# Tiles of the second block asked for earlier, residual adds in a row, four gate buffers and mixes ahead of statistics in a fused FFN, attention, FFN kernel

**Profile.** The page is one execution under the profiler, slowest core; times in us unless marked ns, Lnnn a source line. Parts: engine busy times, 40 slices in busy tenths (PEclk is TensorE's granted clock), DMA queues, the critical chain, the costliest instruction groups (busy, mean ns, idle before and its releaser), DMA issues.

```text
span 1446.7 us, 20762 instructions; the slowest of 8 cores (1441.4 to 1446.7 us)
## 1 busy us (share of the span) xinstructions
PE 1417.7 (98%) x6772; PEld 653.9 (45%) x6772; DVE 687.1 (47%) x1287; ACT 524.0 (36%) x852; POOL 374.5 (26%) x450
## 2 busy tenths in 40 slices
PE   7888999999999999999999999999999999999998
PEld 4433444444444444444444444444444444444443
DVE  6488888862300013433533435354566655544442
ACT  2356455544222224231332233333334433333322
POOL 4065555444400000000111111111233333223331
PEclk9999999999999999999999999999999999999999
DMA  9747665537750001443434434553587373344421
GB/s 174 179 120 190 172 159 138 146 82 142 160 93 0 0 1 21 96 118 73 110 91 98 103 89 104 127 139 97 132 199 232 147 196 98 126 139 146 147 102 74
DMA packets 205513, 172.13 MB, mean 119 GB/s; under 512 B 170448, under 2 KB 170448, under 8 KB 205408
## 3 DMA queue, kind: packets, MB, share of 16 engines
q1 hardware_dynamic: 179632, 92.05, 26.6%
q0 software_dynamic: 25312, 78.66, 20.1%
q10 hardware_dynamic: 464, 0.11, 0.0%
HBM read 92.38 MB, written 58.75 MB: 104 GB/s over the span
## 4 chain that ended last, share of the span: by engine, by line
PE 89%; DVE 4%; DMA 3%; POOL 2%; issue 1%; ACT 0%; DVEq 0%; SPq 0%; POOLq 0%; ACTq 0%
PE ps L809 15%; PE ps L828 15%; PE ps L649 14%; PE ps L642 13%; PE ps L636 13%; PE ps L798 8%; PE ps L786 8%; PE ps L773 4%; DMA xs<-x 1%; DMA wr<-wr 1%; DVE bn L871 1%; DVE xr L899 1%; POOL xs L512 1%; DVE xk L899 1%; DVE r L955 0%
## 5 line engine op out<-in xcount | busy, mean ns | idle before, releaser
L828 PE MATMUL ps<-V,pT 128*128 128x512 bf16 x1056 | 233.1, 379 | 0.0
L809 PE MATMUL ps<-K,Q 128*128 128x512 bf16 (+3 forms) x1152 | 233.1, 361 | 0.0
L649 PE MATMUL ps<-wv,relu 128*128 128x512 bf16 x1008 | 227.2, 384 | 4.7 <-ACT relu L1135 2.6
L636 PE MATMUL ps<-xk,wk 128*128 128x512 bf16 x1024 | 226.1, 381 | 5.4 <-ACT r L1142 2.1
L642 PE MATMUL ps<-wr,xr 128*128 128x512 bf16 x1024 | 226.1, 379 | 0.6 <-ACT r L1142 0.6
L1214 ACT ACTIVATE pc<-ps,nmax 128x512 bf16<-128x512 f32 (+1 forms) x144 | 93.7, 652 | 272.8 <-DVE nmax L1023 187.1
L809 PEld LDWEIGHTS ps<-K,Q 128*128 128x128 bf16 x1152 | 110.6, 98 | 122.1
L636 PEld LDWEIGHTS ps<-xk,wk 128*128 128x128 bf16 x1024 | 100.3, 98 | 128.2 <-issue 9.2
L828 PEld LDWEIGHTS ps<-V,pT 128*128 128x128 bf16 x1056 | 102.3, 98 | 120.8
L649 PEld LDWEIGHTS ps<-wv,relu 128*128 128x128 bf16 x1008 | 99.4, 99 | 127.1 <-issue 12.1
L642 PEld LDWEIGHTS ps<-wr,xr 128*128 128x128 bf16 x1024 | 100.2, 98 | 121.6 <-issue 1.1
(11 more groups left out here) (66 smaller groups left out, 1148.2 us busy)
## 6 DMA issues: line engine op xcount, KB each, us to landing
x<-S_x SPq DMA_DIRECT2D x64, 512.0 KB, 4.1
xs<-x SPq DMA_DIRECT2D x32, 512.0 KB, 4.8
S_x<-xs POOLq DMA_DIRECT2D x32, 512.0 KB, 3.3
S_x<-x POOLq DMA_DIRECT2D x32, 512.0 KB, 4.3
out<-x POOLq DMA_DIRECT2D x30, 512.0 KB, 3.6
S_n<-xn POOLq DMA_DIRECT2D x32, 256.0 KB, 5.8
wk<-wk POOLq DMA_DIRECT2D x16, 256.0 KB, 7.4
wr<-wr POOLq DMA_DIRECT2D x16, 256.0 KB, 8.9
```

What stands on the lines that cost most here:

```text
L636: return e.matmul(bank(b), c3(F["wk"], 1024)[:, c, 128 * oc:128 * oc + 128], c3(F["xk"])[:, c, :], start=(c == 0), stop=(c == 7))
L649: t = e.matmul(bank(b + h), c3(F["relu"])[:, c, 128 * m:128 * m + 128], c3(F["wv"], 1024)[:, c, 512 * h:512 * h + 512], start=(c == 0), st ...
L809: t = e.matmul(bank(p)[:, 0:w], q3[:, k, 128 * (i % 4):128 * (i % 4) + 128], K[:, c, k, 0:w], start=(k == 0), stop=(k == 7 and c < len(wid ...
L828: t = e.matmul(bank(p + h), c3(pT[g % RING], 128)[:, j, :], V[:, 4 * c + j, 512 * h:512 * h + 512], start=(a == 0 and j == 0), stop=(a == ...
```

**Starting point.**

| what | value |
|---|---|
| time, median of 3 runs (lowest, highest) | 1452.82 us (1446.47, 1454.04) |
| profiled execution: its own time, span of the slowest core | 1448.23 us, 1446.7 us |
| PE (TensorE) busy | 1417.7 us, 98% of the span |
| DVE (VectorE) busy | 687.1 us, 47% |
| ACT (ScalarE) busy | 524.0 us, 36% |
| POOL (GpSimd) busy | 374.5 us, 26% |
| chain that ended last | PE 89%, DVE 4%, DMA 3%, POOL 2% |

**Task.**

```python
def ffn(x, W_r, W_k, W_v, mu_r, mu_k):
    x_prev = jnp.concatenate([jnp.zeros((B, 1, C), x.dtype), x[:, :-1, :]], axis=1)
    xr = mu_r * x + (1.0 - mu_r) * x_prev
    xk = mu_k * x + (1.0 - mu_k) * x_prev
    r = jax.nn.sigmoid(jnp.einsum('btc,dc->btd', xr, W_r))
    k = jnp.einsum('btc,dc->btd', xk, W_k)
    return r * jnp.einsum('btc,dc->btd', jnp.square(jax.nn.relu(k)), W_v)

x = x + 0.5 * ffn(layernorm(x))
x = x + attention(layernorm(x))      # causal, one head over 1024 features
x = x + 0.5 * ffn(layernorm(x))
```

**Change tried.** SyncE asks for tiles 4 and 5 when the first chunk of wr has landed, and for 6 and 7 when six chunks have. ScalarE normalizes tiles 4 to 6 ahead of block 0's first sigmoid, and in block 1 one tile within the ReLUs and three behind them. GpSimd makes the four residual adds of block 0 in a row, and the first weights are asked for in another order. The buffers of r are four instead of two in the blocks 0 to 3, so a sigmoid there waits for the add four before it. TensorE turns tiles 6 and 7 after three chunks of the third product. VectorE takes all four stats2 of block 0 together, and makes block 2's mixes between and behind the first two gates of block 1, ahead of the stats of tiles 6 and 7 and the rest.

```diff
--- before.py
+++ after.py
@@ -259,7 +259,7 @@
         return xn2_last[t - NT + 4] if t >= NT - 4 else xn2[t % 2]
 
     def r_buf(n, m):
-        return r_first[m - 2] if n == 0 and m >= 2 else ff(n)["r"][m % 2]
+        return r_first[m - 2] if n < 4 and m >= 2 else ff(n)["r"][m % 2]
 
     pr = [nc.alloc_psum_tensor(f"ps{k}", [128, 1024], F32) for k in range(4)]
 
@@ -357,8 +357,8 @@
         e.wait_ge(nrm_done[1], t + 1)
         if t // 4 == 4:
             for m in (2, 3):
-                wait_emptied(e, ("v", 0, m))
-            e.wait_ge(add_done, 4)
+                wait_emptied(e, ("v", 3, m))
+            e.wait_ge(add_done, 16)
         elif t // 4 == 6:
             for k in (22, 23):
                 e.wait_ge(x1_st[k % XS], 16 * (k // XS + 1))
@@ -370,9 +370,12 @@
     def sp_ffn1(e):
         for t in range(4):
             sp_x(e, t)
-        for k in range(6):
+        e.wait_ge(wr_ld[0], 16)
+        for t in (4, 5):
+            sp_x(e, t)
+        for k in range(1, 6):
             e.wait_ge(wr_ld[k], 16)
-        for t in range(4, 8):
+        for t in (6, 7):
             sp_x(e, t)
         for k in range(6):
             e.wait_ge(wv_ld[k], 16)
@@ -531,32 +534,32 @@
         e.memset(half[:], -0.5).then_inc(half_set, 1)
         e.memset(c3(F1["xnf"], W)[:, :, PAD - 1:PAD], 0.0).then_inc(edge_set, 1)
         e.wait_ge(half_set, 1)
-        e.wait_ge(x_ld[0], 16)
-        for k in range(4):
+        for k in range(2):
+            e.wait_ge(x_ld[k], 16)
+        for k in range(2):
             pool_weights(e, "wk", F1["wk"], k, wk_ld[k])
         pool_rstd1(e, 0)
-        for k in range(4, 6):
+        for k in range(2, 4):
             pool_weights(e, "wk", F1["wk"], k, wk_ld[k])
         pool_rstd1(e, 1)
         pool_rstd1(e, 2)
-        for k in range(6, 8):
+        pool_weights(e, "wk", F1["wk"], 4, wk_ld[4])
+        pool_rstd1(e, 3)
+        for k in range(5, 8):
             pool_weights(e, "wk", F1["wk"], k, wk_ld[k])
-        pool_rstd1(e, 3)
         for k in range(8):
             pool_weights(e, "wr", F1["wr"], k, wr_ld[k])
         for k in range(8):
             pool_weights(e, "wv", F1["wv"], k, wv_ld[k])
         for t in range(4, 8):
             pool_rstd1(e, t)
-        pool_add(e, 0, 0)
-        pool_rstd1(e, 8)
-        pool_rstd1(e, 9)
-        pool_add(e, 0, 1)
-        pool_rstd1(e, 10)
-        pool_rstd1(e, 11)
-        pool_add(e, 0, 2)
+        for m in range(4):
+            pool_add(e, 0, m)
+        for t in range(8, 12):
+            pool_rstd1(e, t)
         for n in range(1, NB):
-            pool_add(e, n - 1, 3)
+            if n > 1:
+                pool_add(e, n - 1, 3)
             if n == 1:
                 pool_rstd(e, 1, 0)
                 pool_rstd(e, 1, 1)
@@ -688,7 +691,7 @@
         pe_turn(e, 4)
         pe_turn(e, 5)
         e.wait_ge(sq_done, 8)
-        for c in range(4):
+        for c in range(3):
             e.wait_ge(wv_ld[c], 16)
             for m in range(3):
                 if c == 0:
@@ -696,7 +699,7 @@
                 mm_v(e, 0, m, c, at_bank[m][0])
         pe_turn(e, 6)
         pe_turn(e, 7)
-        for c in range(4, LEAD):
+        for c in range(3, LEAD):
             e.wait_ge(wv_ld[c], 16)
             for m in range(3):
                 mm_v(e, 0, m, c, at_bank[m][0])
@@ -971,27 +974,32 @@
         dve_edge(e, 1)
         for t in range(8, 12):
             dve_stats1(e, t)
-        dve_stats2(e, 0)
-        dve_stats2(e, 1)
+        for t in range(4):
+            dve_stats2(e, t)
+        dve_gate(e, 1, 0)
+        dve_diff_all(e, 2)
+        dve_gate(e, 1, 1)
+        dve_xk(e, 2, 0, 8)
+        dve_xr(e, 2, 0, 8)
+        dve_edge(e, 2)
         for n in range(1, NB):
             if n > 1:
                 dve_gate(e, n - 1, 3)
-            dve_stats2(e, 4 * n - 2)
-            dve_stats2(e, 4 * n - 1)
-            if n > 1:
+                dve_stats2(e, 4 * n - 2)
+                dve_stats2(e, 4 * n - 1)
                 dve_stats1(e, 4 * n + 8)
                 dve_stats1(e, 4 * n + 9)
-            if n + 1 < NB:
-                dve_diff_all(e, n + 1)
-                dve_xk(e, n + 1, 0, 8)
-                dve_xr(e, n + 1, 0, 5)
-            dve_gate(e, n, 0)
-            if n + 1 < NB:
-                dve_xr(e, n + 1, 5, 8)
-            dve_gate(e, n, 1)
-            if n + 1 < NB:
-                dve_edge(e, n + 1)
-            if n == 1:
+                if n + 1 < NB:
+                    dve_diff_all(e, n + 1)
+                    dve_xk(e, n + 1, 0, 8)
+                    dve_xr(e, n + 1, 0, 5)
+                dve_gate(e, n, 0)
+                if n + 1 < NB:
+                    dve_xr(e, n + 1, 5, 8)
+                dve_gate(e, n, 1)
+                if n + 1 < NB:
+                    dve_edge(e, n + 1)
+            else:
                 dve_stats1(e, 12)
                 dve_stats1(e, 13)
             for m in range(2):
@@ -1138,7 +1146,7 @@
         o = 4 * n + m
         p, h = wait_filled(e, ("r", n, m))
         if o >= 4:
-            e.wait_ge(add_done, o - 1 if o >= 6 else o - 3)
+            e.wait_ge(add_done, o - 1 if o >= 18 else o - 3)
         e.activation(r_buf(n, m)[:], p, AF.Sigmoid).then_inc(h, 1)
 
     def act_ffn1(e):
@@ -1157,36 +1165,40 @@
             z = F1["relu"][:, S * oc:S * oc + S]
             wait_emptied(e, ("k", 0, oc))
             e.activation(z, z, AF.Square).then_inc(sq_done, 1)
+        for t in range(4, 7):
+            act_norm1(e, t)
         act_gate(e, 0, 0)
-        act_norm1(e, 4)
         act_gate(e, 0, 1)
-        act_norm1(e, 5)
+        act_norm1(e, 7)
         act_gate(e, 0, 2)
         act_gate(e, 0, 3)
-        act_norm1(e, 6)
-        act_norm1(e, 7)
         for n in range(1, NB):
             for oc in range(8):
                 act_relu(e, n, oc)
-                if n == 1 and oc in (3, 5):
-                    act_norm1(e, oc + 5)
-                    act_norm1(e, oc + 6)
-            act_norm2(e, 4 * n - 2 if n > 1 else 0)
-            act_norm2(e, 4 * n - 1 if n > 1 else 1)
-            act_gate(e, n, 0)
-            act_gate(e, n, 1)
-            if n == 1:
-                act_norm2(e, 2)
-                act_norm2(e, 3)
+                if n == 1 and oc == 6:
+                    act_norm1(e, 8)
             if n > 1:
+                act_norm2(e, 4 * n - 2)
+                act_norm2(e, 4 * n - 1)
+                act_gate(e, n, 0)
+                act_gate(e, n, 1)
                 act_norm1(e, 4 * n + 8)
                 act_norm1(e, 4 * n + 9)
-            act_gate(e, n, 2)
-            if n == 1:
+                act_gate(e, n, 2)
+                act_norm2(e, 4 * n)
+                act_gate(e, n, 3)
+            else:
+                for t in range(9, 12):
+                    act_norm1(e, t)
+                act_gate(e, 1, 0)
+                act_gate(e, 1, 1)
+                for t in range(4):
+                    act_norm2(e, t)
+                act_gate(e, 1, 2)
+                act_gate(e, 1, 3)
                 act_norm1(e, 12)
                 act_norm1(e, 13)
-            act_norm2(e, 4 * n)
-            act_gate(e, n, 3)
+                act_norm2(e, 4)
             act_norm1(e, 4 * n + 10)
             act_norm2(e, 4 * n + 1)
             act_norm1(e, 4 * n + 11)
```

**Estimate beforehand.** TensorE (98% busy) was taken to bound the kernel, with only its idle time in the first 140 us to win. 3.5 us at the start plus 4 us of waits inside VectorE's run made 7.5 us, 1452.8 to 1445.3 us; range 1439 to 1451.

**Outcome.** The kernel now needs 0.61% more time.

The changed kernel took 1456.94 us (median of 20 runs), the kernel before 1447.03 us (median of 20 runs). The ratio is 1.0061, 95% interval 1.005 to 1.0073: the change made the kernel slower by 0.6%, some 9 us. The median of 1452.82 us quoted ahead of the prediction came from only three runs, so the ratio, not that median, is what the change is judged by. Ratios and intervals leave out executions in which the cores of one die ran at a lower clock, while the medians in us hold them; that matters most for the last but one experiment, whose 1444.68 us would be 1442.05.

The account below looks back on a forecast made before the run.

Parts of the forecast that it names:

- the change pays what it advances that start, plus the waits inside the run: VectorE's nearly unbroken run, 62.8 to 129.51 us: the gain is its earlier start plus waits removed inside, 7.5 us.
- 4 us of waits inside VectorE's run: VectorE, from copying tiles 6 and 7 to block 1's third gate: removed waits save 4 us.
- 3.5 us from an earlier start: VectorE's copy of tiles 6 and 7 starts 3.5 us sooner, as tiles 4 and 5 land some 8 us sooner.
- the strongest route to a loss: Block 0's first sigmoid, held by tile 6's load, delays turns and third product 5 us: 1458 us; chance of slower 0.07.
- The ReLU and sigmoid gaps (2.59 and 2.09 us) close: TensorE's waits in the first 140 us for delayed ReLUs (2.59 us) and a sigmoid (2.09 us) disappear.
- The cause given for the second gap: TensorE's 2.09 us gap in the first 140 us was put down to a sigmoid waiting for a residual add.
- A new wait of some 4 us for the third gate: Block 2's first product: TensorE waits some 4 us for the gate, expected near 122 us, 7.5 us earlier.
- Later blocks keep the lead, and add nothing: Blocks after block 2 are full, so they hold the gain already made and add nothing.
- Matmuls are slower after a gap: TensorE, first 140 us: after gaps 48 matmuls take 12.21 us and 32 take 8.75, against 64 in 13.97.

Follow-up runs that it names:

- the last but one experiment: The changed kernel with the first six tiles' residual adds on one column and block 0's four sigmoids ahead of normalizing tiles 6 and 7: 1444.68 us, ratio 0.9954.

**Why the prediction was wrong.**

Forecast was 7.5 us faster, measured some 9 us slower (ratio 1.0061). The forecast saw rightly that in the new order VectorE's run from its copy of tiles 6 and 7 to the third gate of block 1 holds TensorE in block 2 (it waited 11.10 us there for that gate), and split the gain into 3.5 us from an earlier copy and 4 us from waits inside the run. The main cause of the loss is what neither term held: **with the four residual adds of block 0 in a row, and block 2's mixes moved to where block 1's adds fall, VectorE's mixes stand still while GpSimd adds.** Eight xr mixes went from 5.38 to 12.33 us, eight xk mixes from 5.40 to 8.26. With the adds of the first six tiles done on one column, and nothing else touched, all mixes took 5.4 us again and the kernel took 1448.03 us, 1.0014 of the kernel before in place of 1.0061; VectorE's run from block 1's difference, right behind that copy, to the gate fell from 70.19 to 60.85 us, and block 2's second product began 9.17 us earlier (medians of eight cores). The kernel before gained 4.28 us there from the same narrow adds: its order held an add beside a mix too, but less often.

Point by point:

- *The step that failed: "the change pays what it advances that start, plus the waits inside the run".* It took the work inside the run as fixed. The mixes beside adds made the run 70.19 - 60.85 = 9.34 us longer, and 6.95 + 2.87 us of mixes cover that. Rows of the kernel before could have told it: three xr mixes beside an add of block 1 took 4.16 us there, where eight undisturbed ones took 5.38, or 2.02 for three.
- *4 us of waits inside VectorE's run: right that they go, 2.97 us in size.* In the kernel before, two statistics waited 1.28 and 1.69 us for residual adds; in the changed kernel none does. VectorE before, the slowest core:

```profile
95.03 1.29 DVE L871 BATCH_NORM_STATS2 bn<-xs 128x6 f32<-128x512 f32 x2 [1.28 <-POOL xs L512]
...
98.58 1.29 DVE L871 BATCH_NORM_STATS2 bn<-xs 128x6 f32<-128x512 f32 x2 [1.69 <-POOL xs L512]
...
112.96 4.16 DVE L899 SCALAR_TENSOR_TENSOR xr<-xr,mu_sb,xnf 128x512 bf16<-128x512 bf16 x3
```

  Without adds beside mixes the run was 60.85 us in the new order, 4.37 us less than the 65.22 before. But the kernel before falls to 62.52 us with the same narrow adds, so like for like the new order saves only 1.67 us.
- *3.5 us from an earlier start: wrong in sign, 3.01 us later.* Tile 4 was there 6.51 us earlier in the median (38.15 against 44.66; some 8 forecast), tile 6 only 2.02 us (49.42 against 51.44; 4 forecast). But block 0's first sigmoid now stood behind tile 6's normalization, and TensorE waited 5.69 us for it on the slowest core. The forecast knew this way and gave it as the strongest route to a loss, 5 us at the start and 1458 us in all; it was the smaller of the two causes. That 1458 lies so near the measured 1456.94 is chance: it was counted from 1452.8 us, 5.8 us above the median of 20 runs, and without the mixes beside adds. With the sigmoids put ahead of the normalization of tiles 6 and 7, the run began at 59.25 us, 2.28 us ahead of the kernel before, and the kernel took 1453.62 us (1.0041): the earlier loads and turns were worth two thirds of the 3.5 us, once the order on ScalarE let them.
- *The ReLU and sigmoid gaps (2.59 and 2.09 us) close: right.* Neither is among TensorE's waits after; the 5.69 us are for another sigmoid. The cause given for the second gap, a sigmoid that waits for a residual add, was misread: on the slowest core the add it needs ended at 120.76 us, and the sigmoid began at 126.41, behind three normalizations of ScalarE that waited 5.97 us for GpSimd's powers of the variance.
- *A new wait of some 4 us for the third gate: right in place, 11.1 us in size.* It was 4.57 us on the slowest core with narrow adds. Setting the gate ahead of the statistics is no remedy: so changed, the kernel took 1455.49 us, since the next product then waited 9.37 us for ReLUs behind normalizations that need those statistics.
- *Later blocks keep the lead, and add nothing: right.* They kept the loss: 8.16 us at block 2's second product and 8.16 us at block 7's first.
- *Matmuls are slower after a gap: right, and it came with the new gap.* TensorE's share of the stretch from 125 to 146 us, in the view by windows (length, PE busy and its count, granted clock, DMA share, GB/s), first the kernel before, then after, and last two parts of it after:

```profile
125.00:146.00 21.00, 18.91 (x81) 0.92 0.85 183
```

```profile
125.00:146.00 21.00, 9.87 (x36) 0.76 0.73 176
...
135.00:139.00 4.00, 2.87 (x7) 0.50 1.32 240
139.00:146.00 7.00, 7.00 (x31) 0.91 0.71 254
```

After 11 us of idling the granted clock is 0.50, the level of 1.2 GHz, when the matmuls resume; in the next stretch its mean is 0.91, so most of that ran at 2.4 GHz again.

With narrow adds and the sigmoids moved at once the new order took 0.9954 of the kernel before, 6.7 us less. That this is near the 7.5 us forecast is chance too: that kernel leaves 1023 of 1024 columns of six adds out, and the kernel before with the same narrow adds took 0.999, with block 2's second product 4.28 us earlier. Between these two lies what the new order brings without its collisions and with the sigmoids moved: 2.84 us at that product (129.47 against 132.31), or 0.2%; by the ratios it is about 0.4%, with intervals (0.9927 to 0.9981 and 0.9963 to 1.0017) that overlap. No run shows a form of the new order that does all its adds and gains.

Open also: most of the ratios lie 0.1 to 0.2% above what the start of block 2's second product says (1.0014 with narrow adds, though that product began at 135.58 against 136.59 us). It does not arise in the blocks of the first FFN: at block 7's first product the kernel with narrow adds is still 1.01 us ahead. In the profiled executions the median core ends 0.1 us ahead (1443.2 against 1443.3 us), so some 0.9 us are lost behind block 7's start, and the rest lies in the slowest core's times, which spread from run to run; what makes either was not tested.

**What to carry to other kernels.**

Before putting work "in a row" on one engine, look at what the other engines do in that stretch: two engines that are each free on their own can exclude each other, and the price is then paid by the one that is behind. The profile of the kernel before showed it already (one of eight xr mixes took 2.83 us there, the median 0.74): compare the duration of one instruction in several places (shortest, median, longest), and see what ran beside the long ones. When a wait hangs on an engine that is late, moving the one instruction that is waited for may only uncover the next wait on the same lateness, as the 9.37 us for ReLUs did here; make the late engine's run shorter instead.

**What the runs showed of the hardware.**

A mix (`scalar_tensor_tensor` with two bf16 inputs in SBUF) and GpSimd's add (two float32 inputs in SBUF) do not run side by side: a mix of 0.74 us took up to 3.36 beside an add of 2.36. It works the other way too: the add that began at 105.78 us, 0.23 us after VectorE's subtraction of 2.29 us, took 4.27 us instead of 2.36. Even an add of one column, beside that subtraction, took 2.11 us in the kernel with narrow adds (GpSimd, core 0), where the others of one column took 0.19 to 0.55:

```profile
99.97 2.11 POOL L516 TENSOR_TENSOR xs<-xs,r 128x1 f32<-128x1 f32 x1 [0.78 <-DVE r L959]
```

Not every instruction of VectorE is held: four gates, which read one input from PSUM, took 4.62 us with an add beside them and 4.61 with a narrow one.

The Trainium skill, page "SBUF — State Buffer", section "Who interferes with whom", says that VectorE and GpSimd share one pair of ports as an exclusive lock, that a VectorE instruction with two SBUF inputs contends for it with a GpSimd instruction that reads SBUF, and that one with a single SBUF input outside the two-port modes does not. The traces here agree on all three: 0.74 to 3.36 us, 2.36 to 4.27 us, and 4.62 against 4.61 us.
